# Head stage of a fused four-layer graph network: steps of the group change moved to other units, and all value copies given to ScalarE

## The edit

The order of the work within the head stage changes; what is computed does not. The high half of the transposed input is made at h = 7 of the group two back (it was h = 0 of the next), the low half at h = 0 (was 1), keys and queries at h = 3 (was 2), the output sum at h = 5 (was 6). The normalization runs three groups ahead instead of two, with its statistics at h = 1 (was 0), and three groups of it instead of two are done before the ticks begin. All eight value copies of a group are ScalarE's. The ticks begin one earlier.

```diff
-TICKS = range(-HEADS, UNITS + HEADS)
+TICKS = range(-HEADS - 1, UNITS + HEADS)
...
# GpSimd
-            sweep((STEPS, [(0, h_minus_n)]), (1, [(-4, add_b2), (2, ln_pow(D_PH))]), (2 / NG, [(2, ln_pow(E_PH))]))
+            sweep((STEPS, [(0, h_minus_n)]), (1, [(-4, add_b2), (2, ln_pow(D_PH))]), (3 / NG, [(2, ln_pow(E_PH))]))
...
-                if h == 2 and 0 <= g < NG - 2:
-                    ln_pow_e(g + 2, g % 2, 0)
+                if h == 2 and 0 <= g < NG - 3:
+                    ln_pow_e(g + 3, (g + 3) % 2, 0)
...
# VectorE
-            def keep_odd_V(g, c):
-
-                b = g % 2
-                dve.wait_ge(e_V, g * HEADS + c + 1)
-                back(dve, u_AV, (g - 1) * HEADS)
-                dve.tensor_copy(V[:, b, c // 2, (c % 2) * 512:(c % 2) * 512 + 512], ps[:, 7 - c % 2]).then_inc(e_Vk[1], 1)
...
-                if chunk_of(t - 1) and chunk_of(t - 1)[1] % 2:
-                    keep_odd_V(*chunk_of(t - 1))
-                if h == 1 and 0 <= g + 1 < NG:
+                if h == 0 and 0 <= g + 1 < NG:
                     low_hT(g + 1)
                 if h == 3 and 0 <= g + 1 < NG:
                     low_kq(g + 1)
-                if h == 0 and 0 <= g < NG - 2:
-                    stats_e(g + 2, g % 2, 0)
-                if h == 4 and 0 <= g < NG - 2:
-                    shift_e(g + 2, g % 2, 0)
-                if h == 6 and 0 <= g - 1 < NG:
+                if h == 1 and 0 <= g < NG - 3:
+                    stats_e(g + 3, (g + 3) % 2, 0)
+                if h == 4 and 0 <= g < NG - 3:
+                    shift_e(g + 3, (g + 3) % 2, 0)
+                if h == 5 and 0 <= g - 1 < NG:
                     to_out(g - 1)
...
# ScalarE
-            def keep_even_V(g, c):
+            def keep_V(g, c):
...
-                if chunk_of(t - 1) and chunk_of(t - 1)[1] % 2 == 0:
-                    keep_even_V(*chunk_of(t - 1))
-                if h == 0 and 0 <= g + 1 < NG:
-                    high_hT(g + 1)
+                if chunk_of(t - 1):
+                    keep_V(*chunk_of(t - 1))
+                if h == 7 and 0 <= g + 2 < NG:
+                    high_hT(g + 2)
...
-                if h == 5 and 0 <= g < NG - 2:
-                    apply_e(g + 2, (0, 1))
-                if h == 6 and 0 <= g < NG - 2:
-                    apply_e(g + 2, (2, 3))
+                if h == 5 and 0 <= g < NG - 3:
+                    apply_e(g + 3, (0, 1))
+                if h == 6 and 0 <= g < NG - 3:
+                    apply_e(g + 3, (2, 3))
...
# TensorE
-                if h == 2 and 0 <= g + 1 < NG:
+                if h == 3 and 0 <= g + 1 < NG:
                     keys_and_queries(g + 1)
...
-                if h == 7 and 0 <= g + 2 < NG:
+                if h == 7 and 1 <= g + 2 < NG:
                     transpose_he(g + 2)
```

More of the change, by code:

```diff
@@ L179, in build @@
         e_rows = [sem(f"e_kq_rows_landed{i}") for i in range(2)]
-        e_V, e_Vk = sem("e_V"), [sem("e_V_even_kept_by_scalar"), sem("e_V_odd_kept_by_vector")]
+        e_V, e_Vk = sem("e_V"), sem("e_V_kept")
         e_o, e_th, e_x4 = sem("e_o"), sem("e_tanh"), sem("e_x4")
@@ L653, in _ @@
                        (1, ln_shift(D_PH, True))]),
-                  (2 / NG, [(2, ln_stats(E_PH, lambda g, b: dve.wait_ge(d_x3, g + 1))), (1, ln_shift(E_PH))]))
+                  (3 / NG, [(2, ln_stats(E_PH, lambda g, b: dve.wait_ge(d_x3, g + 1))), (1, ln_shift(E_PH))]))
             def sums(u):
@@ L889, in scale_o, with apply_e @@
                 last.then_inc(d_t, 1)
+            def apply_e(g, graphs):
+                t, b = g + NG * E_PH, g % 2
+                if graphs[0] == 0:
+                    act.wait_ge(ln_nmr, t + 1)
+                    back(act, e_o, g - 3)
+                for j in graphs:
+                    last = act.activation(he_ring[g % 4][:, j], x_all[:, g, j], ACT.Relu, bias=nmr[:, b, j:j + 1],
+                                          scale=rstd[:, b, j:j + 1])
+                if graphs[-1] == GW - 1:
+                    last.then_inc(ln_h, 1)
             sweep((STEPS, [(1, high_h), (-2, keep_nat), (0, reset), (-3, keep_g), (1, high_g), (0, candidate_and_update), (-1, keep_h)]),
                   (1, [(-2, keep_HT), (0, ln_apply(D_PH, hd_s, lambda t: back(act, d_HT, t - NG * D_PH - 1), True)), (-3, scale_o)]),
-                  (2 / NG, [(0, ln_apply(E_PH, work[1], lambda t: None))]))
+                  (3 / NG, [(0, lambda g, b, _: apply_e(g, range(GW)))]))
             def leaky(u):
@@ L927, in keep_even_V @@
                 act.activation(V[:, b, c // 2, (c % 2) * 512:(c % 2) * 512 + 512], ps[:, 7 - c % 2],
[L928 to L939, removed]
+                               ACT.Copy).then_inc(e_Vk, 1)
             def high_hT(g):
@@ L944, in high_hT @@
                 act.wait_ge(e_T, g + 1)
-                back(act, e_Vk[0], (g - 1) * HEADS // 2)
-                back(act, e_Vk[1], (g - 1) * HEADS // 2)
+                back(act, e_Vk, (g - 1) * HEADS)
                 if g < 2:
@@ L1188, in attend @@
                 if h == 0:
-                    pe.wait_ge(e_Vk[0], (g + 1) * HEADS // 2)
-                    pe.wait_ge(e_Vk[1], (g + 1) * HEADS // 2)
+                    pe.wait_ge(e_Vk, (g + 1) * HEADS)
                     back(pe, e_o, g - 1)
@@ L1205, in values @@
                 pe.wait_ge(e_lo, g + 1)
-                back(pe, e_Vk[c % 2], (g * HEADS + c) // 2)
+                back(pe, e_Vk, g * HEADS + c - 1)
                 j, bank, cols = c // 2, 7 - c % 2, slice((c % 2) * 512, (c % 2) * 512 + 512)
```

## What the kernel has to compute

```
h = relu(layernorm(x))                                   # [64, 128, 128]
feat_proj = (h @ fc_w + fc_b).reshape(bs, n, 8, 128).transpose(0, 2, 1, 3)    # the values V
q = feat_proj @ q_w + q_b ; k = feat_proj @ k_w + k_b
masked = leaky_relu(q + swapaxes(k, -1, -2) + (1.0 - adj[:, None]) * -1e9, 0.01)
attn = softmax(masked, axis=-1)
out = (attn @ feat_proj).transpose(0, 2, 1, 3).reshape(bs, n, 8 * 128) @ fp_w + fp_b + h
x = x + sigmoid(out)
```

## Where the time went without the edit

| | |
|---|---|
| median of 3 runs | 1041.77 us (1040.87 to 1042.9) |
| profiled execution | 1042.66 us, span 1040.8 us |
| mean granted TensorE clock | 0.954 |
| TensorE (PE) busy | 925.5 us, 89% |
| VectorE (DVE) busy | 918.9 us, 88% |
| ScalarE (ACT) busy | 750.3 us, 72% |
| GpSimd (POOL) busy | 638.6 us, 61% |

### One profiled run, no edit

The page is one execution under the profiler, slowest core; times in us unless marked ns, Lnnn a source line. Parts: engine busy times, 40 slices in busy tenths (PEclk is TensorE's granted clock), DMA queues, the critical chain, the costliest instruction groups (busy, mean ns, idle before and its releaser), DMA issues.

```text
span 1040.8 us, 18731 instructions
## 1 busy us (share of the span) xinstructions
PE 925.5 (89%) x5433; PEld 788.1 (76%) x5433; DVE 918.9 (88%) x2845; ACT 750.3 (72%) x1517; POOL 638.6 (61%) x560
## 2 busy tenths in 40 slices
PE   5677789999999999999999776698888888988897
PEld 4666678888888888888888675487777777877786
DVE  4798889999999999999799997688888888988896
ACT  3798867676767676676766597487767777877785
POOL 2487435454545454554566575587777777877786
PEclk9999999999999999999999898699989998998999
DMA  6240000000000000000000121010000000000000
GB/s 193 82 122 12 1 1 1 1 2 1 1 1 1 1 1 1 1 2 1 1 1 21 56 80 29 17 32 24 24 24 24 24 24 24 25 25 24 24 24 21
DMA packets 48138, 25.36 MB, mean 24 GB/s; under 512 B 2851, under 2 KB 47606, under 8 KB 48038
## 3 DMA queue, kind: packets, MB, share of 16 engines
q1 hardware_dynamic: 46768, 23.44, 7.9%
q10 hardware_dynamic: 1078, 0.53, 0.2%
q0 software_dynamic: 192, 0.20, 0.1%
HBM read 18.92 MB, written 4.19 MB: 22 GB/s over the span
## 4 chain that ended last, share of the span: by engine, by line
PE 53%; DVE 27%; ACT 10%; issue 6%; POOL 2%; DMA 1%; SPq 1%; DVEq 0%; ACTq 0%; POOLq 0%
PE ps L1075 10%; PE ps L1077 10%; PE ps L1076 10%; PE ps L1128 5%; DVE small L660 5%; PE ps L1107 4%; DVE edges L676 4%; ACT work L753 4%; DVE hT_all L685 3%; DVE gT_all L676 3%; PE ps L1198 3%; DVE bn L426 2%; PE ps L1181 2%; ACT hT_all L887 1%; ACT work L799 1%
## 5 line engine op out<-in xcount | busy, mean ns | idle before, releaser
L371 POOL TENSOR_TENSOR work<-hT_all,work 128x512 f32<-128x512 f32 x80 | 121.1, 1514 | 209.8 <-ACT work L844 209.8
L1075 PE MATMUL ps<-split,gru_w 128*128 128x512 f32 x480 | 197.3, 411 | 1.8 <-DVE split L580 1.8
L1077 PE MATMUL ps<-split,gru_w 128*128 128x512 f32 x480 | 189.9, 396 | 0.0
L1076 PE MATMUL ps<-split,gru_w 128*128 128x512 f32 x480 | 189.9, 396 | 0.0
L396 POOL TENSOR_TENSOR edges<-edges,small 128x512 f32<-128x512 f32 x128 | 139.4, 1090 | 14.5 <-DVE small L665 14.5
L1198 PE MATMUL ps<-hT_all,edges 128*128 128x128 f32 x1024 | 141.0, 283 | 0.5 <-ACT edges L911 0.5
L1198 PEld LDWEIGHTS ps<-hT_all,edges 128*128 128x128 f32 x1024 | 132.1, 200 | 1.5 <-ACT edges L911 0.8
L844 ACT ACTIVATE work<-work,gate_b 128x512 f32<-128x512 f32 x80 | 57.8, 723 | 102.5 <-DVE work L612 102.5
L580 DVE TENSOR_TENSOR split<-hT_all,split 128x512 fp32r<-128x512 f32 x80 | 120.1, 1501 | 7.7 <-ACT split L819 5.5
L911 ACT ACTIVATE edges<-ps 128x512 f32<-128x512 f32 x128 | 76.0, 594 | 62.8 <-PE ps L1181 60.6
L660 DVE TENSOR_REDUCE small<-edges 128x4 f32<-128x512 f32 x128 | 86.6, 676 | 36.0 <-ACT edges L905 35.9
(11 more groups left out here) (169 smaller groups left out, 2364.9 us busy)
## 6 DMA issues: line engine op xcount, KB each, us to landing
gT_all<-in_adj SPq DMA_DIRECT2D x32, 256.0 KB, 2.8
x_all<-in_x SPq DMA_DIRECT2D x16, 256.0 KB, 3.3
work<-in_adj SPq DMA_DIRECT2D x16, 256.0 KB, 2.8
out_x<-x_all SPq DMA_DIRECT2D x16, 256.0 KB, 2.3
gru_w<-split SPq DMA_DIRECT2D x64, 4.0 KB
gru_w<-gru_w SPq DMA_DIRECT2D x64, 4.0 KB
hT_all<-in_L_gnn_fp_w ACTq DMA_DIRECT2D x1, 512.0 KB, 6.9
hT_all<-in_L_gnn_fc_w SPq DMA_DIRECT2D x1, 512.0 KB, 9.4
```

What stands on the lines that cost most here:

```text
L371: pool.tensor_tensor(flat(diff[:, b]), hT_all[:, g], flat(cand_n[:, b]), ALU.subtract).then_inc(c_d, 1)
L1075: pe.matmul(ps[:, bank], hi, split[:, b, src], start=start, stop=False)
L1076: pe.matmul(ps[:, bank], lo, split[:, b, src], start=False, stop=False)
L1077: return pe.matmul(ps[:, bank], hi, split[:, b, src + 1], start=False, stop=stop)
```

## Forecast, written ahead of the run

ScalarE and TensorE together were to bound a group near 20.1 us; 0.9 us of waits made 21.0, saving 2.7 us in about 15 groups, 40 us. Less 3 us given back, 1041.8 - 37 = 1005 us, range 985 to 1029.

## Measured

Faster: a run takes 2.6% less time than it did.

| | before | after |
|---|---|---|
| median | 1042.34 us (1040.87 to 1045.82, 4 runs) | 1015.87 us (1011.02 to 1019.01, 4 runs) |
| ratio to the kernel before | | 0.9737, 95% interval [0.9691, 0.9784] |
| span of the profiled execution | 1040.8 us | 1013.1 us |
| mean granted TensorE clock | 0.954 | 0.975 |

The kernel is 26.5 us faster by the medians.

A forecast was written before the change was run, and what follows sets the result against it.

The forecast's parts named there:

- The wait at keys and queries goes: Head stage, TensorE at keys and queries: the 2.46 us wait per group, 24.6 us in ten groups, should go.
- The clock comes back: Head stage, TensorE: after the wait its clock can fall, to 0.93 or 0.86 a group; work at full clock is 19.5 us.
- Load of the engines: Head stage, per group: four value copies move, VectorE comes from 20.57 to 17.8 us, ScalarE from 17.74 to 20.1 us.
- the engine that everything is late for: Head stage: VectorE, busy 20.57 of 23.6 us a group, to lose four copies of 0.686 us.
- The period of a group: Head stage: bound near 20.1 us by ScalarE and TensorE, with waits 21.0 us, 2.7 us saved in about 15 groups.
- 0.9 us of waits: Head stage, per group: added for ScalarE needing the high half while TensorE transposes, and VectorE's output sum in the ending unit.
- the lump of work: ScalarE, units 5 to 7: might delay exponentials and kept probabilities, stopping TensorE over 2.46 us; time then 1050 us.
- Three microseconds for a third normalization ahead of the ring: Ahead of the head stage's ring: a third normalization gives 3 us of the saving back.
- The sum: Whole kernel: 40 us saved, 3 us given back, 1041.8 - 37 = 1005 us.
- The other side: Slower kernel, chance 0.07: ScalarE's units 5 to 7 stop TensorE over 2.46 us once or twice per group; 1050 us.

## Looking back

### Why the prediction was right in its course and 11 us off in its size

**The main cause.** Before the change TensorE stood still once in each group of graphs, 2.46 us on average, ahead of the keys-and-queries product, because VectorE made the low half of its input only in the unit before, behind 4.65 us of other work, which began with the statistics (L426):

```profile
869.07 0.87 DVE L426 BATCH_NORM_STATS2 bn<-x_all 128x6 f32<-128x128 f32 x4
...
873.72 0.68 DVE L705 TENSOR_TENSOR split<-ps,split 128x512 fp32r<-128x512 f32 x1
...
874.45 0.80 PE L1227 MATMUL ps<-split,Wkq 128*128 128x512 f32 x1 [2.65 <-DVE split L705]
```

Moving that product one unit later, alone, took the kernel from 1043.06 to 1003.8 us. The whole change reached only 1015.87 us, because one of its other parts, the normalization a group further ahead in a ring of four buffers, gave back about 12.5 us: without that wait, the groups from the first such product to the last took 307.3 instead of 319.9 us.

**The wait at keys and queries goes: right.** The prediction took the 24.6 us that TensorE waited in ten groups as removable by distance. (It put the product three units behind the transpose; it is three behind the low half and four behind the transpose.) After the change the wait ahead of the product is 0.0 us over ten groups; only the first product of the stage, before the ring is full, still waits (5.9 us).

**The clock comes back: right.** The prediction divided the group into work at full clock and counted the fall of the clock behind each wait as part of the price. The granted clock of a group was 0.93 before and is 1.00 after, and the 512-wide products of that place take 0.39 us instead of up to 0.80. Within one group of the kernel before, it stood at half, the 1.2 GHz level, in a stretch right behind the pause, and at full, 2.4 GHz, in the rest (the clock is the third number from the end):

```profile
850.60:853.20 2.60, 2.60 (x9) 2.20 (x10) 1.54 (x10) 0.11 (x1) 2.30 (x3) 0.50 0.00 0
853.50:870.00 16.50, 16.49 (x117) 14.67 (x117) 15.01 (x71) 15.60 (x32) 12.92 (x13) 1.00 0.13 37
```

The page "TensorE: Matmul & The Clock Gate" of the Trainium skill, in "What's actually happening", says that the gate's ratio is set by how busy TensorE has been recently. The trace agrees with that: behind a 2.65 us pause the clock is at half and a 512-wide product takes 0.63 us, and in the groups without the pause the clock stays at 1.00 and the product takes 0.39 us.

**Load of the engines: right on ScalarE, no matter on VectorE.** The prediction gave ScalarE 20.1 us a group with eight value copies; it measured 19.62. It gave VectorE 17.8 us; it measured 18.27. But the prediction also described VectorE as the engine that everything is late for, and put its relief among the terms of the new period. With only the copies moved, VectorE fell to 18.87 us of busy time and the kernel took 1042.61 us, ratio 0.9989 [0.997, 1.0009]. With only the product moved, VectorE kept its copies, was busy 20.03 of 20.51 us, and the kernel was 39 us faster. The chain of waits of the kernel before ran mostly through VectorE, and yet its load was not the limit. Why the wait didn't even shrink with the lighter VectorE is only partly shown: the statistics, sums and maximum ahead of the low half still took 4 us, and VectorE's waits for ScalarE's exponentials grew from 34.0 to 52.4 us over the head stage.

**The period of a group: the step that failed.** The prediction took 20.1 us for the busiest engines, ScalarE and TensorE, and added 0.9 us of waits, 21.0 us in all, which would save 2.7 us a group. (Its 23.7 us before is low for the steady groups: 240 us over ten is 24.0.) A group takes 22.05 us. With six buffers instead of four for the normalized input, or with the normalization two groups ahead instead of three, it takes 21.0 us and the kernel 999.11 and 999.97 us. So 21.0 us is right for a kernel without the fault, but that was partly luck. The waits that the prediction named for its 0.9 us did not come: with six buffers ScalarE waits for the transposes once in ten groups, 0.9 us in all, and the chain of waits runs through GpSimd, which the prediction left out of the bound. TensorE's work at full clock was put at 19.5 us, and measured 19.82 us in a group whose products stood close together. The missing 1.05 us is one wait that the prediction didn't list: ScalarE normalizes a group further ahead in a ring of four buffers, and asks for the buffer that VectorE's output sum of the same unit still reads. It waits 0.95 us, and it happened in twelve groups of the run, 11.2 us in all. GpSimd, which needs ScalarE's next result, waits 1.81 us there instead of 0.74, and that difference, 1.07 us, is about that of the period, 1.05 us. The page "PSUM — Partial Sum Buffer" of the Trainium skill, in "Engine vs sequencer instructions", calls ScalarE's queue a strict FIFO; the trace agrees, as the leaky ReLU behind the waiting normalization, whose own input VectorE had made by 872.02 us, starts only at 873.51 us, after it. The prediction had named ScalarE's units 5 to 7 as the danger, and took the lump of work for it. The lump stayed as it was in the kernel with six buffers, at 21.0 us a group, so it wasn't the lump.

**Three microseconds for a third normalization ahead of the ring: too much.** From the last gate product, in an earlier layer, to the first keys and queries it is 69.5 us in the changed kernel and 67.6 us with the product moved alone, so 1.9 us. Most of it comes back at the end, where the kernel has no normalization left to make: with six buffers the last interval between two such products is 19.4 us, and with the normalization two ahead 21.0 us.

**The sum.** Twelve groups at 1.05 us are 12.6 us, and 1005 + 12.6 is 1017.6 us; measured was 1015.87. The profiled spans of the changed kernel and of the one with six buffers differ by 16.4 us, 1013.1 against 996.7. Of this 12.5 us lie in the groups. The other 4 us lie before the last gate product (it starts at 580.85 against 576.90 us), in stages that the change doesn't touch, and there the eight profiled kernels spread over 576.9 to 580.9 us with no regard to the change. Part of that is the first weights, which TensorE waited 13.6 us for instead of 11.8; the rest was not looked into.

**The other side.** The prediction gave a chance of 0.07 to a kernel that gets slower because ScalarE's work in units 5 to 7 stops TensorE for longer than before. TensorE's waits for ScalarE's kept probabilities came to 8.1 us in 220 us after the change, 0.8 us a group against the 2.46 us that it would have had to exceed. With six buffers none of them is left in these groups. So such waits were real, a third of the size, and their cause was the buffer; the clock stayed at 1.00.

### What to carry to other kernels

When one engine waits once per round for a small step of another, first move the consumer later or the producer earlier in the fixed order: here one unit of distance was worth 39 us, and relieving the engine that was waited for was worth nothing. When work is moved further ahead, count the buffers of the ring that holds its result, up to its last reader. Here a lead one longer turned a condition that had always been met into a wait for the present round, and ScalarE's busy time hardly showed it (19.62 us a group with the wait, 19.52 without). Try the parts of a bundled change one by one, since one line of this one was better than all of it.

### What the runs showed of the hardware that was not expected

A wait of 2.65 us once in 23.9 us was enough to bring TensorE's clock to half behind it, in most groups of the kernel before. What the fall costs beyond the wait is not shown, as no run changed the clock and kept the wait: with the product moved alone a group takes 21.0 us on average, 2.9 us less than before, and 20.5 us in the best groups, 3.4 us less. And TensorE's busy time doesn't tell small waits: with the same products at the same full clock a group counts 19.82 us of busy time where the products stand close together (20.51 us a group) and 21.05 us where they stand apart (22.05 us a group).
